# A two-layer vision tower with routed experts: the first layer's expert tiles go from 128 to 256 rows, and the output product is computed turned

## The chip, the core and the metric

One core of a Trainium2 chip. The metric is the device time of one execution in microseconds (us); lower is better.

## The reference

64 images of 3x96x96 become 36 tokens each of width D = 192 (shifted patches, layer norm, projection). Two layers follow, each an attention and a routed feed-forward. The change touches only the experts of the first layer:

```python
def _L0_ffn_ref(x, router_w, router_b, w1, b1, w2, b2, gamma, beta):
    B, N, D, E, K = (4, 1024, 192, 8, 2)          # H = 4 * D = 768
    logits = jnp.einsum('bnd,de->bne', x, router_w) + router_b
    topv, topi = jax.lax.top_k(logits, K)
    w = jax.nn.softmax(topv.astype(jnp.float32), axis=-1).astype(x.dtype)
    ...
    for e in range(E):
        h = jax.nn.gelu(jnp.einsum('bnd,dh->bnh', x, w1[e]) + b1[e], approximate=False)
        y_e = jnp.einsum('bnh,hd->bnd', h, w2[e]) + b2[e]
        out = out + y_e * we[..., e:e + 1]
    y = x + out
    ...
```

There are 64 x 36 = 2304 tokens, each goes to 2 of 8 experts, so 4608 rows pass through an expert. Everything is fp32.

## The kernel before

Tokens are handled in 22 groups of 108 (R = 108, NG = 22), in 11 pairs. The program is one list of instructions for each engine, written out by hand; engines wait for each other through counting semaphores (`wait_ge`, `then_inc`).

**Ahead of the experts.** While the attention of the first layer is worked off pair by pair, GpSimd scatters each token's row of ROW0 = 272 floats (192 features, the last 64 once more, gates and destinations) to its place in the DRAM table `rows_x0`, which has a region for each expert. When the counts are known (`s_tab0`), VectorE works out tables: which expert a tile belongs to (`etab0`) and at which row it starts (`rowtab0`). SyncE and ScalarE then write blocks of padding behind each expert's last row (`rows_x<-in_pad_c`, L624 and L1118, 8 copies from DRAM to DRAM of TS = 128 rows, 136 KB each), so that a tile may read beyond the end.

**The expert stage.** The number of tiles is fixed in the program, NT = (4608 - 8) // 128 + 8 = 43 tiles of 128 rows, whatever the counts are; spare tiles read padding. For tile t:
- SyncE loads 128 rows into one of NX0 = 4 buffers `xin0` (L635).
- TensorE turns them (`rows_in`, L2150, two transposes), VectorE copies the result to `xt0` (L1566).
- GpSimd copies the tile's slice of the first weight, 128x768, to a fixed place (`expert_weights0`, L828); VectorE copies the bias `b1c` (L1572), the folded rest of the weight, `w1hs` (L1575), the gates and the destinations (L1579, L1582).
- TensorE computes the hidden layer (`hidden`): 6 products with 128 rows of contraction (L2164) and 6 with 64 rows, which go in pairs to the two halves of the array (L2167). The weights stand still in the array and the 128 rows of the tile move through it. Results alternate between banks 1, 2 and 3, 4.
- ScalarE applies Gelu in 6 pieces of 128x128 (L1127).
- TensorE computes the output (`output`, L2176): 6 products in which the *hidden rows* stand still and the weight `w2_t`, 192 columns of it, moves. The expert is picked by an address in a register. The result has tokens on partitions.
- VectorE adds the bias `b2_t`, which is broadcast over partitions (L1589); ScalarE multiplies by the gate (`gated0`, L1134); GpSimd scatters the 128 rows to `rows_y0` (L839).

TensorE's order in turn t is: rows_in(t+2), hidden(t+1), output(t). An fp32 product appears in the trace as two MATMUL records, a transpose as one.

**After it.** SyncE waits until all rows have landed (L638), and loads them group by group (L642); VectorE adds them to the residual, norms them, and the second layer's attention begins (L2201, L2214). The second layer has experts of its own, which the change leaves alone.

Of the kernel before, what the change touches and what calls it, by code (L numbers as in the profile page):

```python
# [14 lines left out]
D = 192  # L15
# [17 lines left out]
TS = 128  # L33
H1, D1 = 12, 64
# [10 lines left out]
CAP1 = NTOK + TS  # L45
NT = (N_IMG * TOK * K0 - E0) // TS + E0
# [6 lines left out]
NX0 = 4  # L53
# [5 lines left out]
THR1 = -(-NTOK // TS)  # L59
LAST = (N_IMG * TOK) - (NG - 1) * R  # L60


def vit_tower(nc, x, tok_w, tok_g, tok_be, tok_b, tok_cnt,
              wqkv, bqkv, sel_w, sel_b, temp, wo, bo,
              rt_w, rt_b, w1, w1h, b1, w2, b2, gam, bet,
# [11 lines left out]
    with ExitStack() as ctx:  # L77
# [164 lines left out]
        assert w_at + 3 * F0 <= A1_END  # L242
        b1_t = sb("b1_t", [128, E0 * FB0])
        at2_[0] = 0
        w2_t = part([E0, FB0, D])
        xt0 = [part([2, TS]) for _ in range(2)]
        xin0 = [part([ROW0]) for _ in range(NX0)]
        scratch_at = at2_[0]
        hT0 = [part([FB0, TS]) for _ in range(2)]
        yt0 = [part([D]) for _ in range(4)]  # L250
        assert at2_[0] <= FREE2
        at2_[0] = scratch_at
        cnt0 = part([E0])
        tcmp0 = part([E0, THR1])
# [137 lines left out]
        s_b2 = sem("s_b2")  # L392
# [178 lines left out]

        def use_tables(act, func, n):

            act.activation(warm[0:1, n:n + 1], eps_t[0:1, :], func)

        @block.sync
        def _(sp):
# [39 lines left out]
            sp.dma_start(b2_t[:, :], b2).then_inc(s_b2, 16)  # L617
# [11 lines left out]
            for t in range(NT):  # L629
# [1969 lines left out]
```

## Time and profile before

| | us |
|---|---|
| three runs | 1122.87, 1132.3, 1139.31 |
| median | 1132.3 |
| the profiled execution, its own time | 1125.7 |
| the profiled execution, its span | 1123.9 |

The span runs from the first to the last instruction of the trace; 1.8 us of the execution's own time lie around it. Times inside the trace are counted from the span's start. TensorE is busy for 87% of the span; the mean granted clock is 0.89 of full speed.

### The profile page before, as it was taken

How to read it: one execution, taken by the hardware profiler on the slowest of the kernel's cores; microseconds unless marked ns; L12 is line 12 of the kernel's file. 1: busy time of each engine (PE TensorE's matmuls, PEld its weight loads, DVE VectorE, ACT ScalarE, POOL GpSimd, SP SyncE). 2: the span in 40 equal slices, each digit the busy share in tenths (PEclk: the TensorE clock that was granted, in tenths of full speed). 3: DMA queues.
4: the chain of work that ended last, by engine and by line, in shares of the span. 5: the costliest groups of instructions: out<-in, count | busy, mean ns of one | idle time of the engine just before them, and what ended most of it. 6: DMA issues, size and time to landing. Idle time of an engine off the chain costs nothing.

```text
span 1123.9 us, 23695 instructions
## 1 busy us (share of the span) xinstructions
PE 973.5 (87%) x6899; PEld 841.7 (75%) x6899; DVE 580.2 (52%) x2101; ACT 421.0 (37%) x1518; POOL 550.4 (49%) x892
## 2 busy tenths in 40 slices
PE   7799999998479999994899999999975636999995
PEld 3788888887369999993677788887864535888884
DVE  4556656664323332223566777676542123666658
ACT  1233223322124444442356665465641102444420
POOL 0235566656623344432322467777776473666620
PEclk9989778986579999997999999899986657999998
DMA  7323222332521111112000004200120024444446
GB/s 242 90 68 119 73 70 74 101 101 104 178 78 53 53 53 53 54 44 73 31 14 14 13 27 123 93 25 30 32 71 28 28 82 135 138 139 139 130 154 195
DMA packets 52296, 93.34 MB, mean 83 GB/s; under 512 B 13058, under 2 KB 37574, under 8 KB 51467
## 3 DMA queue, kind: packets, MB, share of 16 engines
q1 hardware_dynamic: 38636, 64.28, 19.1%
q0 software_dynamic: 13152, 26.09, 7.2%
q10 hardware_dynamic: 384, 1.48, 0.5%
q8 instruction: 60, 0.98, 0.4%
q14 instruction: 64, 0.52, 0.2%
HBM read 63.96 MB, written 33.72 MB: 87 GB/s over the span
## 4 chain that ended last, share of the span: by engine, by line
PE 67%; POOL 10%; DVE 8%; issue 6%; DMA 3%; ACT 3%; SPq 3%; ACTq 1%; DVEq 0%; POOLq 0%
PE ps L2176 8%; PE ps L1947 6%; PE ps L2164 5%; PE ps L2422 5%; POOL rows_x L950 5%; PE ps L2437 4%; PE ps L2214 3%; PE ps L2167 3%; PE ps L2237 2%; PE ps L2218 2%; PE ps L2411 2%; POOL arena L957 2%; PE ps L2262 2%; PE ps L2063 2%; ACT arena L1174 2%
## 5 line engine op out<-in xcount | busy, mean ns | idle before, releaser
L996 POOL DMA_INDIRECT rows_y<-arena,dst x87 | 84.0, 966 | 64.2 <-issue 40.9
L950 POOL DMA_INDIRECT rows_x<-arena,pos x88 | 88.9, 1010 | 27.6 <-issue 22.7
L1174 ACT ACTIVATE arena<-arena,nmx 108x108 f32<-108x108 f32 x264 | 97.5, 380 | 11.0 <-DVE nmx L1739 11.0
L1127 ACT ACTIVATE arena<-ps,b1c 128x128 f32<-128x128 f32 x258 | 71.2, 375 | 80.4 <-PE ps L2167 80.4
L839 POOL DMA_INDIRECT rows_y<-arena,dst x43 | 42.3, 984 | 120.0 <-DVE dst L1582 99.2
L2176 PE MATMUL ps<-arena 128*128 x516 | 95.1, 334 | 0.0
L2176 PEld LDWEIGHTS ps<-arena 128*128 128x128 f32 x516 | 82.7, 190 | 5.1
L1947 PE MATMUL ps<-arena 126*108 126x193 f32 x352 | 81.2, 390 | 1.4 <-DVE tmp L1409 1.4
L1589 DVE TENSOR_TENSOR arena<-ps,arena 128x192 f32<-128x192 f32 x43 | 15.4, 358 | 127.7 <-PE ps L2176 127.7
L1947 PEld LDWEIGHTS ps<-arena 126*108 126x108 f32 x352 | 70.4, 212 | 6.8 <-issue 5.0
L2422 PE MATMUL ps<-arena 96*128 (+1 forms) x348 | 73.0, 332 | 0.0
L957 POOL TENSOR_TENSOR arena<-arena,rden 108x432 f32<-108x432 f32 x66 | 58.0, 905 | 30.6 <-DVE rden L1753 30.6
L2164 PE MATMUL ps<-arena 128*128 128x128 f32 x516 | 66.0, 279 | 0.9 <-DVE arena L1575 0.9
L2164 PEld LDWEIGHTS ps<-arena 128*128 128x128 f32 x516 | 62.3, 195 | 1.3 <-issue 1.3
L2422 PEld LDWEIGHTS ps<-arena 96*128 96x128 f32 (+1 forms) x348 | 56.3, 195 | 0.0
L1734 DVE TENSOR_TENSOR arena<-ps,bmask 108x1296 f32<-108x1296 f32 x22 | 33.1, 1503 | 42.6 <-PE ps L2237 42.6
L762 POOL DMA_INDIRECT rows_x<-xr,pos x44 | 45.8, 1042 | 18.3 <-issue 10.1
L1174 ACT ACTIVATION_READ_ACCUMULATOR arena<-arena,nmx 108x1 f32 x264 | 51.8, 196 | 0.0
L1867 DVE COPY arena<-ps 96x256 f32<-96x256 f32 x87 | 36.6, 420 | 28.5 <-PE ps L2411 24.2
L2437 PE MATMUL ps<-arena 97*128 x174 | 51.1, 375 | 0.1
L2262 PE MATMUL ps<-wo_t,arena 128*108 128x192 f32 x264 | 50.7, 345 | 0.0
L2411 PE MATMUL ps<-ident,arena 128*96 128x128 f32 x174 | 34.6, 281 | 17.3 <-DMA arena<-rows_x 17.3
(301 smaller groups left out, 2323.5 us busy)
## 6 DMA issues: line engine op xcount, KB each, us to landing
arena<-rows_x SPq DMA_DIRECT2D x87, 112.0 KB
arena<-in_x SPq DMA_DIRECT2D x22, 425.2 KB
arena<-rows_y SPq DMA_DIRECT2D x21, 324.0 KB
arena<-rows_x SPq DMA_DIRECT2D x43, 136.0 KB, 2.3
arena<-in_w SPq DMA_DIRECT2D x8, 576.0 KB, 6.8
arena<-in_tok_w SPq DMA_DIRECT2D x4, 945.0 KB
yl<-rows_y SPq DMA_DIRECT2D x21, 162.0 KB
arena<-in_w SPq DMA_DIRECT2D x8, 384.0 KB, 5.7
```

Of the source, the lines that this page charges most:

```text
L950: pool.indirect_dma_start(rows_x1, bass.IndirectOffsetOnAxis(pos1[j % 4][0:n, s, k:k + 1], 0), xr[g % 8][0:n, :], None).then_inc(s_scat1[j ...
L957: pool.tensor_tensor(p, p, rden[g % 2][0:R, 4 * b:4 * b + 4].unsqueeze(2).broadcast_to([R, 4, R]), ALU.mult).then_inc(s_pn1, 1)
L996: pool.indirect_dma_start(rows_y1, bass.IndirectOffsetOnAxis(dst1[t % NO][:, :], 0), yt1[t % NO][:, :], None).then_inc(s_ys[t % NO], 16)
L1127: act.activation(hT0[t % 2][:, m, :], bank[1 + 2 * (t % 2) + m % 2][:, m // 2 * TS:(m // 2 + 1) * TS], ACT.Gelu, bias=b1c[t % 2][:, m:m + ...
L1174: ex = act.activation(p1[g % 2][0:R, head_at(n), :], sm[0:R, n, :], ACT.Exp, bias=nmx[g % 2][0:R, n:n + 1], accum_out=den[g % 2][0:R, head ...
L1947: pe.matmul(bank[s][0:R, 0:D + 1], xp[g % XB][0:KP, k, :], weff[0:KP, k, :], start=(k == 0), stop=(k == KB - 1))
L2164: pe.matmul(to(m), w1s[t % 2][:, m * 128:(m + 1) * 128], xt0[t % 2][:, 0, :], start=(m < 2), stop=False)
L2176: mm = pe.matmul(bank[5 + t % 2][:, 0:D], hT0[t % 2][:, m, :], w2_t[:, :, :, :].rearrange("p e m d -> p (e m d)")[:, bass.ds(e * (FB0 * D) ...
L2262: mm = pe.matmul(bank[7][0:R, 0:D], cT[g % 2][:, m, :], wo1_t[:, m, :], start=(m == 0), stop=(m == MB1 - 1))
L2411: tr = pe.transpose(bank[t % 2][0:HW, k * TS:(k + 1) * TS], xin1[t % NX][:, k * HW:(k + 1) * HW], ident[:, :])
L2422: mm = pe.matmul(bank[2 + t % 2][:, 0:FS], xt1[t % 2][0:HW + k, k, :], wgu_t[0:HW + k, :, :, :].rearrange("p e k f -> p (e k f)") [:, bass ...
L2437: pe.matmul(bank[6 + t % 2][:, 0:D], hT1[t % 2][0:F1 + 1, :], wd_t[0:F1 + 1, :, :].rearrange("p e d -> p (e d)")[:, bass.ds(e * D, D)], st ...
```

## The change

Tiles of the first layer's experts have TB = 256 rows, and there are NT = (4608 - 8) // 256 + 8 = 25 of them. Padding blocks, regions and the row tables follow; each padding copy has 256 rows, 272 KB. There are two buffers `xin0` instead of four, each for 256 rows. `rows_in` has 4 transposes. `hidden` streams 256 columns per product; all tiles use the same banks (`inner`), so each product waits for the Gelu pieces of the tile before, and ScalarE's pieces are 128x256.

The output is computed turned: GpSimd also copies the tile's slice of the second weight (128x1152, `output_weights0`) to a fixed place, 96 of its columns stand still in the array at a time and the 256 hidden rows move: 12 products of 256 columns into `bank[5]`, features on partitions. VectorE adds the bias, which now lies on partitions (`tile_out0`, 96x512). TensorE turns the result back with 4 transposes (`rows_back`), ScalarE applies the gate from the bank in two pieces (`gated0`), and GpSimd scatters two times 128 rows. TensorE's order in turn t is: rows_in(t+2), hidden(t+1), rows_back(t-1), output(t). The load of `b2_t` (768 KB) is gone.

```diff
@@ -31,6 +31,7 @@
+TB = 2 * TS
...
-CAP1 = NTOK + TS
-NT = (N_IMG * TOK * K0 - E0) // TS + E0
+CAP1 = NTOK + TB
+NT = (N_IMG * TOK * K0 - E0) // TB + E0
-NX0 = 4
+NX0 = 2
+THR0 = -(-NTOK // TB)
+B1W = FB0 + 2
-              rt_w, rt_b, w1, w1h, b1, w2, b2, gam, bet,
+              rt_w, rt_b, w1, w1h, b1, w2, gam, bet,
...
-        b2_t = arena0[:, 0:E0 * D]
-        yb0 = [arena0[:, (E0 + n) * D:(E0 + n + 1) * D] for n in range(2)]
-        gt0 = [sb(f"gt0_{n}", [128, 1]) for n in range(4)]
+        yt0 = [arena0[:, n * D:(n + 1) * D] for n in range(4)]
+        yT0 = [arena0[:, 4 * D + n * 2 * TB:4 * D + (n + 1) * 2 * TB].rearrange("p (k r) -> p k r", k=2) for n in range(2)]
+        gt0 = [sb(f"gt0_{n}", [128, 2]) for n in range(4)]
...
+        INNER = (0, 2, 1, 3, 4, 5)
+        def inner(m):
+            b, half = ((1, 0), (2, 0), (1, 1), (2, 1), (3, 0), (4, 0))[m]
+            return bank[b][:, half * TB:(half + 1) * TB]
...
-            sp.dma_start(b2_t[:, :], b2).then_inc(s_b2, 16)
-                sp.dma_start(rows_x0[bass.ds(row, TS), :], pad0_c[e, :, :]).then_inc(s_pad0, 16)
+                sp.dma_start(rows_x0[bass.ds(row, TB), :], pad0_c[e, :, :]).then_inc(s_pad0, 16)
...
-                row = sp.value_load(rowtab0[t:t + 1, 0:1], min_val=0, max_val=XROWS0 - TS)
-                sp.dma_start(xin0[t % NX0][:, :], rows_x0[bass.ds(row, TS), :]).then_inc(s_xi0[t % NX0], 16)
+                row = sp.value_load(rowtab0[t:t + 1, 0:1], min_val=0, max_val=XROWS0 - TB)
+                sp.dma_start(xin0[t % NX0], rows_x0[bass.ds(row, TB), :].rearrange("(j p) c -> p j c", j=2)
+                             ).then_inc(s_xi0[t % NX0], 16)
-                sp.wait_ge(s_ys0[n], 16 * ((NT - n + 3) // 4))
+                sp.wait_ge(s_ys0[n], 16 * ((2 * NT - n + 3) // 4))
...
                 if t >= 2:
                     pool.wait_ge(s_hp, t - 1)
                 pool.tensor_copy(w1s[t % 2], w1_t[:, bass.ds(e * F0, F0)]).then_inc(s_w1s, 1)
+                return e
+            def output_weights0(t, e):
+                if t >= 2:
+                    pool.wait_ge(s_yp, t - 1)
+                pool.tensor_copy(w2s[t % 2], w2_t[:, :, :, :].rearrange("p e m d -> p (e m d)")[:, bass.ds(e * (FB0 * D), FB0 * D)]
+                                 ).then_inc(s_w2s, 1)
+            def scatter0(t):
+                pool.wait_ge(s_dst0, t + 1)
+                for j in range(2):
+                    n = 2 * t + j
+                    pool.wait_ge(s_yt0, n + 1)
+                    pool.indirect_dma_start(rows_y0, bass.IndirectOffsetOnAxis(dst0[t % 4][:, j:j + 1], 0),
+                                            yt0[n % 4], None).then_inc(s_ys0[n % 4], 16)
             pool.wait_ge(s_tab0, TAB0)
             pool.wait_ge(s_w1, 16 * (E0 + 2))
-            expert_weights0(0)
-            expert_weights0(1)
+            pool.wait_ge(s_w2, 16 * E0)
+            experts = {0: expert_weights0(0)}
+            output_weights0(0, experts[0])
+            experts[1] = expert_weights0(1)
             for t in range(NT):
                 if t + 2 < NT:
-                    expert_weights0(t + 2)
-                pool.wait_ge(s_dst0, t + 1)
-                pool.wait_ge(s_yt0, t + 1)
-                pool.indirect_dma_start(rows_y0, bass.IndirectOffsetOnAxis(dst0[t % 4][:, :], 0),
-                                        yt0[t % 4][:, :], None).then_inc(s_ys0[t % 4], 16)
+                    experts[t + 2] = expert_weights0(t + 2)
+                if t + 1 < NT:
+                    output_weights0(t + 1, experts[t + 1])
+                if t:
+                    scatter0(t - 1)
+            scatter0(NT - 1)
             def spread_summed0(p):
                 pool.wait_ge(s_mvz, SPENT + p + 1)
...
                 act.wait_ge(s_b1c, t + 1)
                 if t >= 2:
                     act.wait_ge(s_yp, t - 1)
-                for m in range(FB0):
-                    act.activation(hT0[t % 2][:, m, :], bank[1 + 2 * (t % 2) + m % 2][:, m // 2 * TS:(m // 2 + 1) * TS], ACT.Gelu,
-                                   bias=b1c[t % 2][:, m:m + 1]).then_inc(s_hg, 1)
+                for m in INNER:
+                    act.activation(hT0[t % 2][:, m, :], inner(m), ACT.Gelu, bias=b1c[t % 4][:, m:m + 1]).then_inc(s_hg, 1)
             def gated0(t):
-                act.wait_ge(s_yb0, t + 1)
-                if t >= 4:
-                    act.wait_ge(s_ys0[t % 4], 16 * (t // 4))
-                act.activation(yt0[t % 4][:, :], yb0[t % 2][:, :], ACT.Copy, scale=gt0[t % 4][:, :]).then_inc(s_yt0, 1)
+                act.wait_ge(s_yq, t + 1)
+                act.wait_ge(s_gt0, t + 1)
+                for j in range(2):
+                    n = 2 * t + j
+                    if n >= 4:
+                        act.wait_ge(s_ys0[n % 4], 16 * (n // 4))
+                    act.activation(yt0[n % 4], bank[6][:, j * D:(j + 1) * D], ACT.Copy, scale=gt0[t % 4][:, j:j + 1]
+                                   ).then_inc(s_yt0, 1)
             for t in range(NT):
                 gelu(t)
-                if t >= 1:
-                    gated0(t - 1)
+                if t >= 2:
+                    gated0(t - 2)
+            gated0(NT - 2)
             gated0(NT - 1)
             act.wait_ge(s_w4, 5 * 16)
...
             def tile_expert0(t):
                 e = dve.value_load(etab0[t:t + 1, 0:1], min_val=0, max_val=E0 - 1)
-                if t >= 2:
-                    dve.wait_ge(s_hg, FB0 * (t - 1))
-                dve.tensor_copy(b1c[t % 2][:, :], b1_t[:, bass.ds(e * FB0, FB0)]).then_inc(s_b1c, 1)
+                if t >= 4:
+                    dve.wait_ge(s_hg, FB0 * (t - 3))
+                dve.tensor_copy(b1c[t % 4][:, :], b1_t[:, bass.ds(e * B1W, B1W)]).then_inc(s_b1c, 1)
                 if t >= 2:
                     dve.wait_ge(s_hp, t - 1)
                 dve.tensor_copy(w1hs[t % 2], w1h_t[:, bass.ds(e * (F0 // 2), F0 // 2)]).then_inc(s_w1hs, 1)
                 dve.wait_ge(s_xi0[t % NX0], 16 * (t // NX0 + 1))
                 if t >= 4:
-                    dve.wait_ge(s_yt0, t - 3)
-                dve.tensor_copy(gt0[t % 4][:, :], xin0[t % NX0][:, bass.ds(e + DX, 1)]).then_inc(s_gt0, 1)
+                    dve.wait_ge(s_yt0, 2 * (t - 3))
+                dve.tensor_copy(gt0[t % 4][:, :], xin0[t % NX0][:, :, bass.ds(e + DX, 1)].rearrange("p j c -> p (j c)")
+                                ).then_inc(s_gt0, 1)
                 if t >= 4:
-                    dve.wait_ge(s_ys0[t % 4], 16 * (t // 4))
-                dve.tensor_copy(dst0[t % 4][:, :], xin0[t % NX0][:, bass.ds(e + (DX + E0), 1)]).then_inc(s_dst0, 1)
-                return e
-
-            def tile_out0(t, e):
+                    for j in range(2):
+                        n = 2 * (t - 4) + j
+                        dve.wait_ge(s_ys0[n % 4], 16 * (n // 4 + 1))
+                dve.tensor_copy(dst0[t % 4][:, :], xin0[t % NX0][:, :, bass.ds(e + (DX + E0), 1)].rearrange("p j c -> p (j c)")
+                                ).then_inc(s_dst0, 1)
+            def tile_out0(t):
+                dve.wait_ge(s_yp, t + 1)
+                dve.wait_ge(s_b1c, t + 1)
                 if t >= 2:
-                    dve.wait_ge(s_yt0, t - 1)
-                dve.wait_ge(s_yp, t + 1)
-                dve.tensor_tensor(yb0[t % 2][:, :], bank[5 + t % 2][:, 0:D], b2_t[:, bass.ds(e * D, D)], ALU.add).then_inc(s_yb0, 1)
+                    dve.wait_ge(s_yq, t - 1)
+                dve.tensor_tensor(yT0[t % 2][0:HW, :, :], bank[5][0:HW, 0:2 * TB].rearrange("p (k r) -> p k r", k=2),
+                                  b1c[t % 4][0:HW, FB0:B1W].unsqueeze(2).broadcast_to([HW, 2, TB]), ALU.add).then_inc(s_yb0, 1)
             dve.wait_ge(s_w1, 16 * (E0 + 2))
-            experts = {}
             tile_rows0(0)
-            experts[0] = tile_expert0(0)
+            tile_expert0(0)
             tile_rows0(1)
-            experts[1] = tile_expert0(1)
+            tile_expert0(1)
             for t in range(NT):
                 if t + 2 < NT:
                     tile_rows0(t + 2)
-                    experts[t + 2] = tile_expert0(t + 2)
-                tile_out0(t, experts[t])
+                    tile_expert0(t + 2)
+                tile_out0(t)
             dve.wait_ge(s_w4, 5 * 16)
...
             pe.matmul(bank[4][:, 0:E0], ones[0:R, :], total0[NG % 3][0:R, :], start=True, stop=True).then_inc(s_cnt0, 1)

-            for k, w in enumerate((s_w1, s_w2)):
-                pe.wait_ge(w, 16 * (E0 + 2 * (1 - k)))
             pe.wait_ge(s_rv0, rv0(NP - 1, "key"))
             pe.wait_ge(s_tab0, TAB0)
-
-            def expert0(t):
-                return pe.value_load(etab0[t:t + 1, 0:1], min_val=0, max_val=E0 - 1)
             def rows_in(t):
                 pe.wait_ge(s_xi0[t % NX0], 16 * (t // NX0 + 1))
                 if t >= 2:
                     pe.wait_ge(s_tT, t - 1)
                 for k in range(2):
-                    tr = pe.transpose(bank[(0, 7)[t % 2]][:, k * TS:(k + 1) * TS], xin0[t % NX0][:, k * KA:(k + 1) * KA], ident[:, :])
+                    for j in range(2):
+                        tr = pe.transpose(bank[(0, 7)[t % 2]][:, k * TB + j * TS:k * TB + (j + 1) * TS],
+                                          xin0[t % NX0][:, j, k * KA:(k + 1) * KA], ident[:, :])
                 tr.then_inc(s_tTp, 1)
             def hidden(t):
                 pe.wait_ge(s_tT, t + 1)
                 pe.wait_ge(s_w1s, t + 1)
                 pe.wait_ge(s_w1hs, t + 1)
-                if t >= 2:
-                    pe.wait_ge(s_hg, FB0 * (t - 1))
-
-                def to(m):
-                    return bank[1 + 2 * (t % 2) + m % 2][:, m // 2 * TS:(m // 2 + 1) * TS]
-
                 for m in range(FB0):
-                    pe.matmul(to(m), w1s[t % 2][:, m * 128:(m + 1) * 128], xt0[t % 2][:, 0, :], start=(m < 2), stop=False)
+                    if t:
+                        pe.wait_ge(s_hg, FB0 * (t - 1) + (2, 4, 2, 4, 5, 6)[m])
+                    pe.matmul(inner(m), w1s[t % 2][:, m * 128:(m + 1) * 128], xt0[t % 2][:, 0, :], start=(m not in (2, 3)),
+                              stop=False)
                 for m in range(FB0):
                     of = slice(m % 2 * KH, (m % 2 + 1) * KH)
-                    mm = pe.matmul(to(m), w1hs[t % 2][of, m // 2 * 128:(m // 2 + 1) * 128], xt0[t % 2][of, 1, :],
-                                   start=False, stop=(m >= FB0 - 2))
+                    mm = pe.matmul(inner(m), w1hs[t % 2][of, m // 2 * 128:(m // 2 + 1) * 128], xt0[t % 2][of, 1, :],
+                                   start=False, stop=(m >= 2))
                 mm.then_inc(s_hp, 1)
-            def output(t, e):
-                if t >= 2:
-                    pe.wait_ge(s_yb0, t - 1)
-                for m in range(FB0):
-                    pe.wait_ge(s_hg, FB0 * t + m + 1)
-                    mm = pe.matmul(bank[5 + t % 2][:, 0:D], hT0[t % 2][:, m, :],
-                                   w2_t[:, :, :, :].rearrange("p e m d -> p (e m d)")[:, bass.ds(e * (FB0 * D) + m * D, D)],
-                                   start=(m == 0), stop=(m == FB0 - 1))
+            def output(t):
+                pe.wait_ge(s_w2s, t + 1)
+                if t:
+                    pe.wait_ge(s_yb0, t)
+                for n, m in enumerate(INNER):
+                    pe.wait_ge(s_hg, FB0 * t + n + 1)
+                    for k in range(2):
+                        mm = pe.matmul(bank[5][0:HW, k * TB:(k + 1) * TB], w2s[t % 2][:, m * D + k * HW:m * D + (k + 1) * HW],
+                                       hT0[t % 2][:, m, :], start=(n == 0 and k == 0), stop=(n == FB0 - 1 and k == 1))
                 mm.then_inc(s_yp, 1)
-            experts = {0: expert0(0), 1: expert0(1)}
+            def rows_back(t):
+                pe.wait_ge(s_yb0, t + 1)
+                if t:
+                    pe.wait_ge(s_yt0, 2 * t)
+                for j in range(2):
+                    for k in range(2):
+                        tr = pe.transpose(bank[6][:, j * D + k * HW:j * D + (k + 1) * HW], yT0[t % 2][0:HW, k, j * TS:(j + 1) * TS],
+                                          ident[0:HW, 0:HW])
+                tr.then_inc(s_yq, 1)
             rows_in(0)
             rows_in(1)
             hidden(0)
                     rows_in(t + 2)
                 if t + 1 < NT:
                     hidden(t + 1)
-                if t + 2 < NT:
-                    experts[t + 2] = expert0(t + 2)
-                output(t, experts[t])
+                if t:
+                    rows_back(t - 1)
+                output(t)
+            rows_back(NT - 1)
             pe.wait_ge(s_yb0, NT)
             pe.wait_ge(s_w4, 5 * 16)
```

## Rows read from the trace of the kernel before

**Rows 1.** The page's part 1, TensorE's row.
```profile
PE 973.5 (87%) x6899; PEld 841.7 (75%) x6899; DVE 580.2 (52%) x2101; ACT 421.0 (37%) x1518; POOL 550.4 (49%) x892
```

**Rows 2.** Busy time by stretch: expert stage's first tiles, then its run.
```profile
core 0: us, PE busy (x) PEld busy (x) DVE busy (x) ACT busy (x) POOL busy (x), PEclk, DMA share, GB/s
318.70:325.60 6.90, 6.90 (x51) 6.31 (x51) 1.98 (x10) 1.65 (x6) 0.83 (x1) 0.70 0.19 55
325.60:420.00 94.40, 94.40 (x782) 89.12 (x781) 27.72 (x123) 43.98 (x147) 36.42 (x40) 1.00 0.18 54
420.00:511.00 91.00, 91.00 (x758) 85.76 (x757) 26.59 (x120) 42.12 (x140) 36.41 (x40) 1.00 0.16 48
```

**Rows 3.** The chain that ended last, one tile: start, us, what.
```profile
327.81 0.22 PE ps L2150 x2
328.02 1.34 PE ps L2164 x12
329.37 0.87 PE ps L2167 x12
330.23 2.15 PE ps L2176 x12
332.38 0.22 PE ps L2150 x2
```

**Rows 4.** Waits, 318 to 517: us in total, times, longest.
```profile
DVE arena L1589 <- PE ps L2176: 126.1, 42, 4.0
ACT arena L1127 <- PE ps L2167: 80.4, 43, 21.8
PE ps L2164 <- DVE arena L1575: 0.9, 1, 0.9
```

**Rows 5.** Timeline of TensorE, one tile: start, us to last record's end.
```profile
487.74 0.38 PE L2150 MATMUL ps<-ident,arena 128*128 128x128 f32 x2
487.96 1.50 PE L2164 MATMUL ps<-arena 128*128 128x128 f32 x12
489.39 0.94 PE L2167 MATMUL ps<-arena 64*128 64x128 f32 x12
490.26 2.22 PE L2176 MATMUL ps<-arena 128*128 x12
```

**Rows 6.** Single lines: duration ns min/median/max, first and last start, forms (stationary, moving).
```profile
L2164 PE MATMUL ps<-arena x516: 272/275/553, 318.7 to 511.8; 128*128 128x128 f32 x172
L2176 PE MATMUL ps<-arena x516: 326/326/430, 325.6 to 516.8; 128*128 x172
L2000 PE MATMUL ps<-xT,wqkv_t x88: 343/346/568, 46.6 to 261.5; 96*96 96x216 f32 x44, 97*96 97x216 f32 x44
L2214 PE MATMUL ps<-xT,arena x144: 346/346/729, 534.9 to 807.0; 128*128 128x216 f32 x144
L2225 PE MATMUL ps<-arena,xT x48: 486/486/573, 545.3 to 823.6; 128*108 128x384 f32 x48
```

**Rows 7.** Timeline of TensorE: four transposes of 108 columns.
```profile
547.60 0.59 PE L2201 MATMUL ps<-ident,xn 108*128 108x108 f32 x4
```

**Rows 8.** Timeline of ScalarE and GpSimd in the same tile.
```profile
490.38 1.66 ACT L1127 ACTIVATE arena<-ps,b1c 128x128 f32<-128x128 f32 x6 [1.41 <-PE ps L2167]
...
490.71 0.84 POOL L828 COPY arena<-arena 128x768 f32 x1
```

**Rows 9.** Single lines of ScalarE and VectorE, by width.
```profile
L1127 ACT ACTIVATE arena<-ps,b1c x258: 358/372/394, 323.2 to 514.3; 128x128 f32<-128x128 f32 x129
...
L1154 ACT ACTIVATE arena<-ps x33: 525/530/538, 539.8 to 796.0; 128x432 f32<-128x432 f32 x33
...
L1566 DVE COPY arena<-ps x43: 411/414/425, 317.0 to 506.7; 128x256 f32<-128x256 f32 x43
```

**Rows 10.** The chain at the stage's beginning.
```profile
309.33 3.85 DMA rows_x<-in_pad_c
...
313.96 2.18 DMA arena<-rows_x
...
318.70 2.90 PE ps L2164 x12
321.60 1.48 PE ps L2167 x12
```

**Rows 11.** Busy time while the padding is written.
```profile
306.00:312.00 6.00, 0.00 (x0) 0.00 (x0) 0.00 (x0) 0.00 (x0) 4.92 (x6) 0.50 0.74 235
```

**Rows 12.** The chain at the stage's end.
```profile
517.29 0.37 DVE arena L1589
...
517.68 0.46 ACT arena L1134
...
518.19 0.71 issue
518.90 2.35 DMA rows_y<-arena,dst
```

More of the change, by code:

```diff
@@ L241, in vit_tower @@
         w1hs = [arena1[:, w_at + 2 * F0 + n * F0 // 2:w_at + 2 * F0 + (n + 1) * F0 // 2] for n in range(2)]
-        assert w_at + 3 * F0 <= A1_END
-        b1_t = sb("b1_t", [128, E0 * FB0])
+        w2_at = w_at + 3 * F0
+        assert w2_at + FB0 * D <= A1_END
+        w2s = [wqkv_t[:, :, :].rearrange("p k d -> p (k d)"), arena1[:, w2_at:w2_at + FB0 * D]]
+        b1_t = sb("b1_t", [128, E0 * B1W])
         at2_[0] = 0
         w2_t = part([E0, FB0, D])
-        xt0 = [part([2, TS]) for _ in range(2)]
-        xin0 = [part([ROW0]) for _ in range(NX0)]
+        xin0 = [part([2, ROW0]) for _ in range(NX0)]
         scratch_at = at2_[0]
-        hT0 = [part([FB0, TS]) for _ in range(2)]
-        yt0 = [part([D]) for _ in range(4)]
+        hT0 = [part([FB0, TB]) for _ in range(2)]
         assert at2_[0] <= FREE2
+        at2_[0] = FREE2 + 3 * A1 + 8 * 128 + A1 // 2
+        xt0 = [part([2, TB]) for _ in range(2)]
+        assert at2_[0] <= 18560
         at2_[0] = scratch_at
         cnt0 = part([E0])
-        tcmp0 = part([E0, THR1])
+        tcmp0 = part([E0, THR0])
         tiles0 = part([E0])
@@ L263, in vit_tower @@
         assert at2_[0] <= scratch_at + 2 * F0
-        b2_t = arena0[:, 0:E0 * D]
-        yb0 = [arena0[:, (E0 + n) * D:(E0 + n + 1) * D] for n in range(2)]
-        b1c = slots("b1c", [128, FB0])
-        gt0 = [sb(f"gt0_{n}", [128, 1]) for n in range(4)]
-        dst0 = [sb(f"dst0_{n}", [128, 1], u32) for n in range(4)]
+        yt0 = [arena0[:, n * D:(n + 1) * D] for n in range(4)]
+        yT0 = [arena0[:, 4 * D + n * 2 * TB:4 * D + (n + 1) * 2 * TB].rearrange("p (k r) -> p k r", k=2) for n in range(2)]
+        b1c = [sb(f"b1c_{n}", [128, B1W]) for n in range(4)]
+        gt0 = [sb(f"gt0_{n}", [128, 2]) for n in range(4)]
+        dst0 = [sb(f"dst0_{n}", [128, 2], u32) for n in range(4)]
         rows_x0 = nc.dram_tensor("rows_x0", (XROWS0, ROW0), fp32).ap()
-        rows_y0 = nc.dram_tensor("rows_y0", (NTOK * K0 + 2 * E0 * TS, D), fp32).ap()
-        assert 2 * E0 * CAP1 > (E0 * CAP1 + E0 * TS) and 16 * E0 >= NT
+        rows_y0 = nc.dram_tensor("rows_y0", (NTOK * K0 + 2 * E0 * TB, D), fp32).ap()
+        assert 2 * E0 * CAP1 > (E0 * CAP1 + E0 * TB) and 16 * E0 >= NT
         yl0 = [sb(f"yl0_{n}", [128, K0 * D]) for n in range(4)]
@@ L1117, in _ @@
                 row = act.value_load(padtab0[0:1, e:e + 1], min_val=0, max_val=1 + E0 * CAP1)
-                act.dma_start(rows_x0[bass.ds(row, TS), :], pad0_c[e, :, :]).then_inc(s_pad0, 16)
+                act.dma_start(rows_x0[bass.ds(row, TB), :], pad0_c[e, :, :]).then_inc(s_pad0, 16)
             act.wait_ge(s_tab0, TAB0)
@@ L2563 @@
     wqkh1 = wqkh1.reshape(2 * KH, 8 * 128)
+    b12 = np.zeros((128, E0, B1W), np.float32)
+    b12[:, :, 0:FB0] = a["L0_ffn_b1"].reshape(E0, FB0, 128).transpose(2, 0, 1)
+    b12[0:HW, :, FB0:] = a["L0_ffn_b2"].reshape(E0, 2, HW).transpose(2, 0, 1)
     arrays = dict(
```

24 lines of the change are left out of this document (12 added, 12 removed).

## The prediction

> **What bounds the kernel now.** I read the page's shares first: TensorE is busy for 87% of the span, no other engine for more than 52% [rows 1]. A share over the whole span says nothing of one stage, so next comes the busy time by stretch. From 325.6 to 511.0 us TensorE is busy in every microsecond, with the granted clock at 1.00, which is 2.4 GHz; VectorE has 54 of 185 us, ScalarE 86, GpSimd 73 [rows 2]. That is the expert stage which the change rebuilds. The chain of work that ended last says whether the busy time also sets the end: it runs through TensorE alone, in a pattern of 0.22 + 1.34 + 0.87 + 2.15 us that begins anew after 332.38 - 327.81 = 4.57 us [rows 3]. 43 tiles of it are 196.7 us; from the first hidden product (318.70) to the end of the last output product (517.09, where the chain's VectorE step begins 0.2 later) there are 198.4. The waits say the same from the other side: VectorE waits 126 us for L2176 and ScalarE 80 us for L2167, while TensorE waits for another engine once, 0.9 us [rows 4]. So in this stage only TensorE's own work counts, and the question is whether a tile of 256 rows costs it less than two of 128.
>
> **The price of one record.** A busy TensorE may still be limited by loading weights rather than by streaming, and the two give opposite answers here. Durations settle it. A record with 192 moving columns takes 326 ns, one with 384 takes 486: 160 ns for 192 more, 0.833 ns a column, two cycles at 2.4 GHz. 216 columns fit (346 ns), and with a stationary part of only 96 columns it is still 346 ns [rows 6]: narrow weights are no cheaper. Records overlap, so what counts is the distance between starts. For 12 records in 2.22 us, less the last one's 0.326 and one switch of 0.10, it is (2.22 - 0.43) / 11 = 0.163 us with 192 columns; for L2164 it is (1.50 - 0.275) / 11 = 0.111 us with 128 [rows 5, 6]. Columns at 0.833 ns give 0.160 and 0.107, so a fixed 3 to 5 ns is left and streaming is the limit at both widths. The 64-row products L2167 run two at a time: 12 records in about six steps of 0.111. What a tile has beyond these is 4.57 - (2 x 0.108 + 12 x 0.111 + 6 x 0.111 + 12 x 0.163) = 0.40 us, four switches between full-height and half-height products at 0.1 each.
> A record of 256 columns is in no row. From 192 columns it is 0.163 + 64 x 0.000833 = 0.216 us; the bound below is twice 0.107, 0.213, above twice 0.111, 0.223.
>
> **A tile of 256 rows on TensorE.**
> - rows_in: 4 transposes at 0.108 = 0.43.
> - hidden, full height: 12 records at 0.216 = 2.59. Two old tiles took 24 x 0.111 = 2.67, so almost nothing is gained.
> - hidden, half height: 6 steps at 0.216 = 1.30, against 1.34.
> - output: 12 products instead of 6 each for two tiles, that is 24 records at 0.216 = 5.18, against 24 x 0.163 = 3.91. This is the main loss, 1.27 us for 256 rows: the old form streams 6 x 192 x 2 = 2304 columns, the new one 12 x 256 = 3072, since only 96 of the array's 128 columns hold weights.
> - rows_back, new: 4 transposes. Those of 108 columns start every (0.59 - 0.256 - 0.06) / 3 = 0.09 us [rows 7], so 0.36; above, 0.44 at the 128-column distance.
> - switches: 0.40, and perhaps 0.05 to 0.2 more around the 96-row transposes; I take 0.45.
> The sum is 10.31 us, from 10.1 to 10.6. Two old tiles took 9.15.
>
> **The number of tiles.** It is fixed in the program: 43 x 128 = 5504 rows become 25 x 256 = 6400, 16% more rows for 4608 useful ones. 25 x 10.31 = 257.7 against 196.7: +61.0 us, from +56 to +68. Of this some 30 us are the added rows (7 half tiles at 4.6) and 30 the dearer tile.
>
> **What covers the rest.** Turn by turn nothing else comes near 10.3 us. ScalarE's Gelu pieces start every (1.66 - 0.37) / 5 = 0.26 us [rows 8]; 128 more columns at about 0.8 ns (530 ns for 432 columns against 372 for 128 is 0.5 [rows 9], and I keep some room) make 0.36, 2.2 us for six, and two gates about 0.8. gelu(t) starts when hidden(t) ends and has rows_back(t-2), output(t-1) and rows_in(t+2), 6.0 us, before hidden(t+1) asks for its banks: 3.8 us of room. GpSimd copies 768 columns in 0.84 us [rows 8], so 1152 in 1.25, and with two scatters at some 1.3 us each it has 4.9 us of work. What is queued behind its new wait on the output product is one scatter, whose rows are needed at the stage's end alone. VectorE's 512-column copy and bias addition take about 0.64 each (414 ns for 256 columns, 0.875 ns a column [rows 9]). Two input buffers look scarce, but the load for tile t+4 is issued some 3 us into turn t, behind the destinations of tile t+2, and is needed in turn t+2, 17 us later; before, such a load took 2.2 us to land [rows 10]. If one of these covers were gone, its excess over the room would come back 25 times.
>
> **The beginning.** Between the tables and the first tile lies the padding. The last copy lands 3.85 us after its issue [rows 10]; from 306 to 312 us the DMA engines are at 0.74 of their time and move 235 GB/s [rows 11], for 1.1 MB of padding and 0.5 MB of rows. The padding doubles. 1.1 MB more at 235 GB/s are 4.7 us; at 318 GB/s (235 / 0.74) into the free quarter of those 6 us it is 2.0. I take 3.6. The first load has twice the bytes: 0.6 us more, from 0 to 2.2 [rows 10]. Two more transposes at half clock 0.45, a wider copy 0.2. Together +4.9, from 2.6 to 7.5.
> The first hidden products run at 1.2 GHz: 2.90 + 1.48 us against 1.34 + 0.87, 2.2 us lost [rows 3, 10]. The granted clock of those first 7 us is 0.70 [rows 2]. The first products are longer now, so I take 2.6. New is that hidden(1) follows hidden(0) at once and waits for its Gelu pieces: 4 to 6 pieces less what TensorE does meanwhile, 1.2 us, once. The two rows_in of the start and the last rows_back are outside the stretch. So it becomes 257.7 + 2.6 + 1.2 - 0.87 - 0.36 = 260.3 against 198.4: +61.9.
>
> **The end.** After the last product the chain has 0.37 + 0.46 + 0.71 + 2.35 us of steps [rows 12]. New: the addition 0.3 longer, four transposes with their end and a wait 0.65, and a second scatter behind the first 1.26: +2.2, from 1.5 to 4. The removed load of 768 KB and its wait were over long before the tables, and I count them at nothing; a gain there would need the load to hold up a scatter, and the chain shows only compute then. After the stage all goes on as before; where the clock rises there may differ by 2 or 3 us either way.
>
> **Sum.** 61.9 + 4.9 + 2.2 = +69.0 us. Against the profiled execution that is 1125.7 + 69 = 1194.7. The median of the runs is 6.6 us above that execution, and the runs span 16 us, so I put the forecast at 1197.
>
> **The rivals.**
> *A wide record is cheap (the other side: faster).* If the stage were limited by something paid once for each record, 42 steps at the 128-column distance of 0.111 and 1.24 us of transposes and switches would make 5.9 us a tile, 148 us in all, and the result 1125.7 - 49 + 8 = 1085 us. For it speaks that TensorE loads weights in 75% of the span [rows 1]. Against it speak the three widths [rows 6]. Break-even is (196.7 - 9) / 25 = 7.5 us a tile, 0.149 us a record; a record of only 192 columns already takes 0.163.
> The Trainium skill has a rule on this side ("TensorE: Matmul & The Clock Gate", section "Back-to-back issue gap"): in a sustained stream of weight loads and matmuls it states 81 ns at 128 columns and 131 ns at 512, far from four times as much. By it an estimate for 256 columns is 1.2 times the 128-column price, and the change would gain some 17 us. The trace disagrees: from 192 to 384 columns the duration grows by the full 0.833 ns a column [rows 6].
> *The new order puts Gelu into TensorE's path (slower still).* All tiles share one set of banks. Should hidden(t+1) have to wait in each turn for the Gelu of tile t, six pieces, 2.2 us a turn, 55 us in all: 1197 + 55 = 1252. It decides when ScalarE has over 3.8 us beyond its 2.2 between two hidden groups; its gates take 0.8 and come after.
> *Something gives part of it back.* A product's 96 columns leave room in the array, and switches may vanish under longer streams: 0.5 us a tile is 12 us, 1182, inside my range. To come within 2% it would need 47 us, 1.9 us a tile, and no row has a term of that size other than the columns themselves.
>
> **How the numbers follow.** My forecast has 0.88, the cheap record 0.03, Gelu in the path 0.06, a gift of over 45 us 0.03. About 2% is what a measurement of this kernel can tell from no change. So faster by over 2% has 0.03, within 2% 0.03, slower 0.94. The range takes the tile's 10.1 to 10.6 us (-5, +7), the beginning (-2, +3), the end (-1, +2), 3 us behind the stage and 8 for where a median may fall among runs: 1174 to 1218.
>
> **What the new profile should show.** The chain in the stage again TensorE alone, with a period of 10.3 us. L2176's successor 24 records a tile, 0.216 us apart, of about 379 ns. L2164's successor 2.6 us. No wait of TensorE for ScalarE after the second tile. The first hidden product at about 323.6 instead of 318.7, the stage's last product near 584. I am wrong if records of 256 columns start less than 0.2 us apart, if TensorE idles in each turn, or if the padding takes over 8 us more.

## The result

The changed kernel is slower: 1191.9 us (median of 4 runs, 1185.3 to 1199.6) against 1133.9 us (4 runs, 1122.9 to 1139.3). The ratio is 1.053 with a 95% interval of 1.042 to 1.063. Its profiled execution took 1185.3 us, with a span of 1183.3; that is 59.4 us more than the span before, and the landmarks below add up to it. One run of all that follow, 1168.9 us in the first experiment, was in a slower state at a lower granted clock and stands in no median and no ratio.

### The profile page after: what moved, and what is told of

It is laid out like the page before. It is cut to its first block, busy times and chain, and to the rows that moved or that the text cites. A ratio compares the mean times of both kernels' runs of the same rounds, so it can differ in the third digit from the quotient of the medians.

```text
span 1183.3 us, 22176 instructions
## 1 busy us (share of the span) xinstructions
PE 1023.7 (87%) x6665; PEld 846.7 (72%) x6665; DVE 578.0 (49%) x1993; ACT 404.0 (34%) x1417; POOL 570.1 (48%) x906
## 4 chain that ended last, share of the span: by engine, by line
PE 70%; POOL 11%; DVE 7%; issue 5%; DMA 3%; ACT 3%; SPq 1%; POOLq 0%; DVEq 0%; ACTq 0%
PE ps L2211 11%; PE ps L2196 6%; PE ps L1986 6%; PE ps L2466 5%; POOL rows_x L982 4%; PE ps L2481 4%; PE ps L2258 3%; PE ps L2200 3%; PE ps L2281 2%; PE ps L2262 2%; POOL arena L989 2%; PE ps L2455 2%; PE ps L2306 2%; PE ps L2102 2%; PE ps L2039 1%
## 5 line engine op out<-in xcount | busy, mean ns | idle before, releaser
L1159 ACT ACTIVATE arena<-ps,b1c 128x256 f32<-128x256 f32 x150 | 57.5, 482 | 197.4 <-PE ps L2200 197.4
L856 POOL DMA_INDIRECT rows_y<-arena,dst x50 | 48.9, 977 | 153.4 <-ACT arena L1168 145.7
L1028 POOL DMA_INDIRECT rows_y<-arena,dst x87 | 84.5, 972 | 64.0 <-issue 42.4
L1628 DVE TENSOR_TENSOR arena<-ps,b1c 96x512 f32<-96x512 f32 x25 | 17.2, 687 | 195.9 <-PE ps L2211 195.9
L989 POOL TENSOR_TENSOR arena<-arena,rden 108x432 f32<-108x432 f32 x66 | 58.1, 906 | 30.6 <-DVE rden L1792 30.6
L2196 PE MATMUL ps<-arena 128*128 128x256 f32 x300 | 71.2, 388 | 0.8 <-POOL arena L842 0.5
L2211 PE MATMUL ps<-arena,wqkv_t 128*96 128x256 f32 x312 | 69.6, 379 | 0.0
L2211 PE MATMUL ps<-arena 128*96 128x256 f32 x288 | 64.1, 379 | 0.0
L2196 PEld LDWEIGHTS ps<-arena 128*128 128x128 f32 x300 | 56.4, 195 | 8.8 <-issue 1.4
L2211 PEld LDWEIGHTS ps<-arena,wqkv_t 128*96 128x96 f32 x312 | 49.8, 163 | 15.5 <-issue 0.3
L2211 PEld LDWEIGHTS ps<-arena 128*96 128x96 f32 x288 | 46.0, 163 | 14.0
L776 POOL DMA_INDIRECT rows_x<-xr,pos x44 | 45.5, 1034 | 18.4 <-issue 10.1
```

The costliest lines, as they stand in the source:

```text
L776: pool.indirect_dma_start(rows_x0, bass.IndirectOffsetOnAxis(pos0[r % 2][0:n, s, k:k + 1], 0), xr0[g % 4][0:n, :], None).then_inc(s_scat0[ ...
L856: pool.indirect_dma_start(rows_y0, bass.IndirectOffsetOnAxis(dst0[t % 4][:, j:j + 1], 0), yt0[n % 4], None).then_inc(s_ys0[n % 4], 16)
L989: pool.tensor_tensor(p, p, rden[g % 2][0:R, 4 * b:4 * b + 4].unsqueeze(2).broadcast_to([R, 4, R]), ALU.mult).then_inc(s_pn1, 1)
L1028: pool.indirect_dma_start(rows_y1, bass.IndirectOffsetOnAxis(dst1[t % NO][:, :], 0), yt1[t % NO][:, :], None).then_inc(s_ys[t % NO], 16)
L1159: act.activation(hT0[t % 2][:, m, :], inner(m), ACT.Gelu, bias=b1c[t % 4][:, m:m + 1]).then_inc(s_hg, 1)
L2196: pe.matmul(inner(m), w1s[t % 2][:, m * 128:(m + 1) * 128], xt0[t % 2][:, 0, :], start=(m not in (2, 3)), stop=False)
```

## The profile after

TensorE's share of the whole span is the same 87% as in [rows 1], although it works 50 us longer.

```profile
PE 1023.7 (87%) x6665; PEld 846.7 (72%) x6665; DVE 578.0 (49%) x1993; ACT 404.0 (34%) x1417; POOL 570.1 (48%) x906
```

By stretch, the expert stage of the changed kernel answers to [rows 2]: TensorE is idle for 0.5 us while the second tile starts and has no gap after it, and the clock is again 1.00. The columns are those of [rows 2].

```profile
322.00:420.00 98.00, 97.51 (x535) 75.21 (x535) 22.27 (x59) 29.02 (x81) 34.53 (x36) 1.00 0.16 45
420.00:560.00 140.00, 140.00 (x768) 108.46 (x768) 30.45 (x79) 39.42 (x109) 53.46 (x55) 1.00 0.14 42
```

The chain shows one tile of 256 rows; it answers to [rows 3]. L2185 turns the rows in, L2196 and L2200 are the hidden layer, L2221 turns the result back, L2211 is the output.

```profile
342.62 0.44 PE ps L2185 x4
343.06 2.59 PE ps L2196 x12
345.65 1.50 PE ps L2200 x12
347.15 0.48 PE ps L2221 x4
347.62 5.18 PE ps L2211 x24
352.81 0.44 PE ps L2185 x4
```

The period is 352.81 - 342.62 = 10.19 us. Two tiles before took 9.15. The hidden layer at full height has 2.59 for 2 x 1.34, at half height 1.50 for 2 x 0.87, the output 5.18 for 2 x 2.15, and 0.48 is new. 24 output records in 5.18 us are 0.216 each. A duration of a record confirms the width:

```profile
L2211 PE MATMUL ps<-arena,wqkv_t x312: 377/379/457, 327.0 to 572.4; 128*96 128x256 f32 x156
```

379 ns is what 326 ns at 192 columns [rows 6] and 64 more at 0.833 ns make, with 96 stationary columns as much as with 128: L2196, which has 128, also shows 379.

The waits in the stage (total, times, longest) answer to [rows 4]. The engines that read TensorE's results wait for it 25 times, once a tile. TensorE itself waits four times, always at the stage's two ends: L2221 twice for VectorE's bias addition in the last two turnings back, and L2196 twice in the first two tiles.

```profile
ACT arena L1159 <- PE ps L2200: 197.4, 25, 27.2
DVE arena L1628 <- PE ps L2211: 195.9, 25, 9.1
PE ps L2221 <- DVE arena L1628: 1.6, 2, 0.8
PE ps L2196 <- POOL arena L842: 0.5, 1, 0.5
PE ps L2196 <- DVE arena L1610: 0.3, 1, 0.3
```

The chain at the stage's beginning, which answers to [rows 10]:

```profile
309.45 2.68 DMA arena<-rows_x
...
312.26 1.10 PE ps L2185 x4
...
315.17 4.77 PE ps L2196 x12
319.94 1.52 PE ps L2200 x12
...
322.52 3.06 PE ps L2196 x12
```

The second tile's hidden products begin at 322.52, behind a wait of 0.5 us that the profile puts down to GpSimd. But GpSimd had copied this tile's weights by 305.8 us. What the program has the products wait for at that point (`s_hg`) is two Gelu pieces of the first tile, and ScalarE is at work on them:

```profile
321.54 2.30 ACT L1159 ACTIVATE arena<-ps,b1c 128x256 f32<-128x256 f32 x6 [27.21 <-PE ps L2200]
```

And at its end, which answers to [rows 12]. The first two lines are the last-but-one tile's bias and turning back, on which the last output product has to wait.

```profile
566.33 0.70 DVE arena L1628
...
567.07 0.55 PE ps L2221 x4
567.62 5.20 PE ps L2211 x24
...
572.84 0.70 DVE arena L1628
...
573.59 0.56 PE ps L2221 x4
...
574.17 0.74 ACT arena L1168 x2
...
575.35 0.97 POOL rows_y L856
...
576.63 2.33 DMA rows_y<-arena,dst
```

To see how late the stage begins, one needs a landmark that both kernels have: VectorE's first table step, the padding positions (`padtab`), and the first tile's load. The timeline has them in the kernel before:

```profile
303.86 0.14 DVE L1539 CAST padtab<-ps 1x8 int32<-1x8 f32 x1
313.96 5.87 SPq L635 DMA_DIRECT2D arena<-rows_x  x5
```

and in the changed one:

```profile
296.73 0.14 DVE L1575 CAST padtab<-ps 1x8 int32<-1x8 f32 x1
309.45 8.13 SPq L648 DMA_DIRECT2D arena<-rows_x  x4
```

With these and the chains, the 59.4 us of the spans are split without a remainder (all in us; but for the first row, each stretch begins where the one above ends):

| stretch | before | after | difference |
|---|---|---|---|
| span's start to the first table step | 303.86 | 296.73 | -7.1 |
| to the first hidden product | 14.84 | 18.44 | +3.6 |
| to the end of the last output product | 198.4 | 257.65 | +59.3 |
| to the last scatter's landing | 4.2 | 6.1 | +2.0 |
| to the span's end | 602.6 | 604.3 | +1.7 |

## Experiments

The theory is that of the prediction: TensorE's streamed columns set the stage, one part of the loss being the form of the output, the other the added rows. The rivals are a price by record, the new waits, and a loss that lies in one part alone. The first two experiments do one part of the change each; with the kernel before and the changed one they make a square.

**Wide tiles, old output.** From the changed kernel, with the bias, the gates and the load of `b2_t` put back to suit it (not shown):

```diff
-                for n, m in enumerate(INNER):
-                    pe.wait_ge(s_hg, FB0 * t + n + 1)
-                    for k in range(2):
-                        mm = pe.matmul(bank[5][0:HW, k * TB:(k + 1) * TB], w2s[t % 2][:, m * D + k * HW:m * D + (k + 1) * HW],
-                                       hT0[t % 2][:, m, :], ...)
+                for j in range(2):
+                    for n, m in enumerate(INNER):
+                        pe.wait_ge(s_hg, FB0 * t + n + 1)
+                        mm = pe.matmul(bank[5 + t % 2][:, j * D:(j + 1) * D], hT0[t % 2][:, m, j * TS:(j + 1) * TS],
+                                       w2s[t % 2][:, m * D:(m + 1) * D], start=(n == 0), stop=(n == FB0 - 1))
...
-                    rows_back(t - 1)
```

> Tiles of 256 rows as in the changed kernel, but the output product as before (hidden rows stand still, 192 weight columns move, bias on columns, no turning back). Theory (TensorE's streamed columns set the stage): period 0.44 + 2.59 + 1.50 + 4.10 = 8.6 us, 25 tiles 216 us, 19 more than before; with 3.6 at the beginning and 1.5 at the end +24 us, ratio 1.021. Rival (the loss is the added rows alone, a wide record costs what two narrow ones cost in every form): 25 x 9.15 = 229, +37 us, 1.033. Rival (the loss is all in the turned output): no slower than before, 1.00.

Measured: 1150.4 us (median of 3 runs), ratio to the kernel before 1.020 (1.011 to 1.030). The chain of this kernel has

```profile
342.06 4.10 PE ps L2216 x24
346.15 0.44 PE ps L2190 x4
346.59 2.59 PE ps L2201 x12
349.18 1.50 PE ps L2205 x12
350.68 4.10 PE ps L2216 x24
```

a period of 350.68 - 342.06 = 8.62 us, 25 of them 215.5, 18.8 more than 196.7. Per row the wide tile is cheaper here (8.62 against 9.15 for 256 rows), and the 16% more rows turn that into a loss. Both rivals fail: by the first the period would be 9.15 us, and by the second there would be no loss, while the whole interval lies above 1. Whether the loss reaches 2% is open.

**Narrow tiles, turned output.** The changed kernel with 128-row tiles:

```diff
-TB = 2 * TS
+NJ = 1
+TB = NJ * TS
-NX0 = 2
+NX0 = 4
...
-                for j in range(2):
+                for j in range(NJ):
```

> Tiles of 128 rows (43 of them, four input buffers), with the turned output of the changed kernel and its order of work. Theory: period 0.22 + 1.34 + 0.87 + 24 x 0.1115 + two transposes 0.18 + switches 0.2 to 0.3 = 5.3 to 5.4 us, 43 of them 231 us, +34 us, ratio 1.03. Rival (new waits for Gelu, for the copied output weights and for the bias cause the loss): TensorE idles in each turn, over 6 us a tile, +60 us or more, since the cover is half as long. Rival (the form is free, rows are all): 1.00.

Measured: 1162.8 us (4 runs), ratio 1.029 (1.022 to 1.036). Its chain:

```profile
355.15 0.22 PE ps L2186 x2
355.37 1.34 PE ps L2197 x12
356.71 0.87 PE ps L2201 x12
357.57 0.32 PE ps L2222 x2
357.89 2.62 PE ps L2212 x24
360.51 0.22 PE ps L2186 x2
```

The period is 5.36 us, with no idle time of TensorE in it, so the new waits cost nothing even with half the cover: the rival of over 6 us a tile is refuted, and so is the one that the form is free. 43 x 5.36 = 230.5, +33.8. The output has 2.62 + 0.32 us for 2.15. So the two parts have 18.8 and 33.8 us in the stage, together 52.6; the change has 25 x 10.19 - 196.7 = 58.1, since the dearer form is also paid for the added rows (33.8 x 6400 / 5504 = 39.3, and 39.3 + 18.8 = 58.1).

**Gelu twice.** The changed kernel with every piece also computed into spare space:

```diff
                 for m in INNER:
+                    act.activation(spare[m][:, :], inner(m), ACT.Gelu, bias=b1c[t % 4][:, m:m + 1])
                     act.activation(hT0[t % 2][:, m, :], inner(m), ACT.Gelu, bias=b1c[t % 4][:, m:m + 1]).then_inc(s_hg, 1)
```

> The changed kernel with every Gelu piece computed a second time into spare space, which doubles ScalarE's work between two groups of hidden products (2.3 us more a tile). Theory: 3.8 us of room, so the period stays 10.19 us and the time that of the changed kernel, 1185 to 1200. Rival (TensorE waits for Gelu in each turn): +2.3 us a tile, 57 us, about 1245.

Measured: 1191.7 us in one run, where the changed kernel has 1185.3 to 1199.6. Busy time from 400 to 500 us, first of the changed kernel, then of this one:

```profile
400.00:500.00 100.00, 100.00 (x551) 77.36 (x550) 22.82 (x60) 27.36 (x77) 38.73 (x40) 1.00 0.16 46
```

```profile
400.00:500.00 100.00, 100.00 (x553) 77.47 (x552) 41.95 (x60) 49.51 (x136) 38.65 (x40) 1.00 0.17 49
```

ScalarE's column goes from 27 to 50 us and TensorE's stays at 100. The period stays too, 10.18 us in this kernel's chain:

```profile
400.29 0.44 PE ps L2187 x4
...
410.47 0.44 PE ps L2187 x4
```

So in the steady part of the stage Gelu is covered, with at least the added 2.2 us a tile to spare. VectorE's column grows from 23 to 42 us through one instruction: the copy of two gate columns shows 2254 ns in mean instead of 156, and its work is the same. That may be time in which it stands behind ScalarE's gates, which no run shows; the period shows that it delays nobody.

**Padding of 256 rows in the kernel before.**

```diff
+TB = 2 * TS
-CAP1 = NTOK + TS
+CAP1 = NTOK + TB
...
-                sp.dma_start(rows_x0[bass.ds(row, TS), :], pad0_c[e, :, :]).then_inc(s_pad0, 16)
+                sp.dma_start(rows_x0[bass.ds(row, TB), :], pad0_c[e, :, :]).then_inc(s_pad0, 16)
```

> The kernel before with padding blocks of 256 rows instead of 128, nothing else. Theory (the doubled padding makes the later beginning): the first tile's load is issued 12.7 us after the first table step instead of 10.1, the stage keeps 4.57 us a tile, the total grows by 2 to 4 us, which is under what the times can tell. Rival (the scatters' landing or the larger tile loads make it): still 10.1 us.

Measured: 1124.1 us in one run. The landmarks:

```profile
294.29 0.14 DVE L1540 CAST padtab<-ps 1x8 int32<-1x8 f32 x1
307.12 12.85 SPq L636 DMA_DIRECT2D arena<-rows_x  x7
```

12.83 us between them, as in the changed kernel (12.72), against 10.10 before. In the other kernels with 128-row padding the stretch is 10.2 (narrow tiles, turned), 9.7 and 10.1 (the two below), in the other two with 256-row padding 12.3 and 12.3. So the padding accounts for some 2 to 3 us of the later beginning, 2.2 to 2.7 when each is held against the kernel before. It need not be the padding itself that lands last: in the chain of the kernel before it is [rows 10], and in this experiment's too, but in the changed kernel's chain it is GpSimd's last scatter of rows, on its way at the same time (6.39 us from issue to landing). The one run cannot tell a difference of 2 to 4 us in the total; the stretch between the landmarks can.

**Two tiles at a time.** The sum of the prediction had left 0.40 us a tile for switches between full-height and half-height products. If that reading holds, there should be a version that is faster than both kernels. From the kernel before, on TensorE (with more buffers for hidden rows, biases, gates and destinations, and the other engines in the same order by pairs):

```diff
-                for m in range(FB0):
-                    pe.matmul(to(m), w1s[t % 2][...], xt0[t % 2][:, 0, :], start=(m < 2), stop=False)
-                for m in range(FB0):
-                    ...
-                    mm = pe.matmul(to(m), w1hs[t % 2][...], xt0[t % 2][of, 1, :], ...)
+                for t in pair(p):
+                    for m in range(FB0):
+                        pe.matmul(to(t, m), w1s[t % 2][...], xt0[t % 2][:, 0, :], start=(m < 2), stop=False)
+                for t in pair(p):
+                    for m in range(FB0):
+                        ...
+                        mm = pe.matmul(to(t, m), w1hs[t % 2][...], xt0[t % 2][of, 1, :], ...)
```

> The kernel before (128-row tiles, old output form), with two tiles taken together on TensorE: full-height hidden products of both, then half-height products of both, then the outputs of both; more buffers for what lies between. Nothing else. Theory (a tile of the kernel before has 4.17 us of streaming and 0.40 us of switches between full-height and half-height weights, and a pair shares the switches): 8.75 us a pair instead of 9.15, 21.5 pairs, 8.6 us less, about 1 us of it given back at the beginning; ratio 0.993, at the edge of what the times can tell, so the period decides. Rival (the 0.40 us are a fixed cost of each tile, or Gelu and the gates of two tiles in a row hold TensorE up): 9.15 us a pair or more, 1.00 or above.

Measured: 1124.4 us (12 runs) against 1127.8 (17 runs), ratio 0.9957 (0.9928 to 0.9986). The gain is small but the whole interval lies below 1. The period missed: the chain has

```profile
348.00 0.59 PE ps L2161 x4
348.58 0.12 issue
348.71 4.16 PE ps L2188 x24
352.87 2.68 PE ps L2174 x24
355.55 1.54 PE ps L2179 x24
```

9.07 us a pair. The half-height group and the outputs gave back 0.34 us (1.54 for 2 x 0.87, 4.16 for 2 x 2.15), and the rows turned in (0.59 for 2 x 0.22) and an issue gap of 0.12 took 0.27 of it. What is left, 0.08 us in 21.5 pairs, is 1.7 us, at the small end of the interval (1.6 to 8.1 us).

**The same with the registers loaded earlier.** The gap stands behind two loads of a register on TensorE's sequencer, the part of the engine that reads its instructions (duration in ns, as in [rows 6]):

```profile
L2154 PEldq TENSOR_LOAD <-etab x43: 298/310/496, 307.1 to 507.0; - x43
```


```diff
+                for t in pair(p + 1):
+                    experts[t] = expert0(t)
                 if p + 1 < PT:
                     hidden(p + 1)
                 for t in pair(p + 2):
                     rows_in(t)
-                for t in pair(p + 1):
-                    experts[t] = expert0(t)
```

> The paired kernel again, with the two register loads that pick the output's expert moved from just ahead of the outputs to ahead of the hidden products. In the paired kernel's trace a pair takes 9.07 us: the half-height group and the outputs gave back 0.34 us of switches, but the turning of rows takes 0.59 instead of 0.44 and 0.1 us of issue stands ahead of the outputs, right behind two register loads on TensorE's sequencer. Theory (the sequencer is late with the outputs' first instructions because of the loads): 8.75 to 8.8 us a pair, 21.5 pairs, 6 us less than the paired kernel, ratio to the kernel before 0.990. Rival (the 0.25 us are a switch of their own, or ScalarE's and VectorE's hand-over): still 9.07 us, 0.996.

Measured: 1117.4 us (8 runs) against 1129.6 (13 runs), ratio 0.990 (0.987 to 0.994), the fastest version. 21.5 pairs at 0.44 us less are 9.5 us, inside the interval (7 to 15 us). Its chain:

```profile
349.94 2.68 PE ps L2174 x24
352.62 1.54 PE ps L2179 x24
354.16 0.59 PE ps L2161 x4
354.75 3.90 PE ps L2188 x24
```

8.71 us a pair. The issue gap is gone, and 24 output records take 3.90, which is 0.163 each and nothing beside. The rows still take 0.59, so the expected 8.75 came about in another way than thought: 0.15 us of switch stay, at the rows instead of the outputs, and what the early loads gave back is the 0.26 us of the outputs plus the 0.12 of issue.

## Why the prediction was right, and where its terms missed

The forecast was 1197 (1174 to 1218) and the time 1191.9; against the profiled executions it was +69.0, and +59.6 came. The mechanism was the one named. That the median fell within 5 us of the forecast is in part luck: the four runs scatter over 14 us, and the step from one profiled execution to the other is 9.4 us short. Step by step:

**TensorE alone bounds the stage:** shown. No gap once the second tile runs; doubled Gelu left the period at 10.18 us, and with half the cover TensorE still had no idle time.

**The price of a 256-column record, 0.216 us:** shown, 5.18 / 24 = 0.216. The same number comes out of the Trainium skill ("TensorE: Matmul & The Clock Gate", section "Back-to-back issue gap"): its formula for an isolated matmul at the full clock is columns / 2.4 plus 2.5 ns, and if a record streams its 256 columns twice, an estimate by it is 216 ns. By that formula, the trace agrees. The other statement in that section of the Trainium skill, 81 ns at 128 columns and 131 at 512 in a sustained stream, would have made the wide tiles cheap; here records of 128, 192 and 256 columns start 0.111, 0.163 and 0.216 us apart, nearly in proportion.

**A tile at 10.31 us:** 10.19. The streaming terms hold to 0.01. What missed is the sum of turning back and switches: 0.81 was taken, and 10.19 - (0.43 + 2.59 + 1.30 + 5.18) = 0.69 is left. 25 x 0.12 = 3.0 us too much.

**Half of the loss from rows, half from the form:** the split was 30 and 30. Counted in the prediction's way, 7 half tiles at 4.57 are 32.0 us and the dearer tile is 25 x (10.19 - 9.15) = 26.0, together the 58.1 but for rounding. But this is not what each part of the change costs when it is made alone. The square gives 18.8 us to wide tiles and 33.8 to the form, with 5.5 that need both: wide tiles cost less than their added rows, because they save 0.53 us for 256 rows (8.62 against 9.15), and the prediction had set that saving off against the form without saying so.

**The stage as a whole, +61.9:** +59.3. The 3.0 us above make most of the difference. The start of the stage held what was named: the first products at the lower clock lost 2.2 us for 2.6 taken (4.77 + 1.52 against 2.59 + 1.50), and the wait for Gelu cost about 1.0 for 1.2 (0.49 idle, then 3.06 against 2.59). One wait was not foreseen and costs 0.8. In the last turn there is no hidden group between output and turning back, so TensorE waits for VectorE's bias addition: from 566.3 to 567.1. The prediction had looked at the last turning back only.

**The beginning, +4.9:** +3.6. Padding 2.6 for 3.6 taken; the first load 0.5 for 0.6; the transposes, the wider copy and the steps between them 0.5 for 0.65.

**The end, +2.2:** +2.0, in the steps that were named.

**Ahead of the stage, nothing; behind it, 2 or 3 us either way:** -7.1 and +1.7. The -7.1 is the largest miss; with it the first hidden product comes at 315.2 us instead of 323.6, and the stage's last ends at 572.8 instead of near 584. The first table step comes at these times in the eight profiled kernels:

| kernel | first table step, us | of it at half clock, us |
|---|---|---|
| before | 303.9 | 100.5 |
| changed | 296.7 | 90.3 |
| padding of 256 rows | 294.3 | 83.4 |
| wide, old output | 303.0 | 100.0 |
| narrow, turned | 307.9 | 110.3 |
| Gelu twice | 301.9 | 96.5 |
| pairs; pairs with early loads | 305.0; 302.8 | 103.1; 103.3 |

TensorE has the same 1664 records up to there in all of them. The changed kernel and its relative, Gelu twice, have the same program up to there on every engine, and yet 296.7 and 301.9. So the 7.1 us are not shown to be the change's doing, and most of them go with the clock. From 20 to 290 us the two earliest kernels have a mean granted clock of 0.85, the others 0.83 or 0.84. The second column says the same in us: how long the granted clock stood at 1.2 GHz instead of 2.4 before the landmark. Half of that time is an estimate of what it costs against the full clock, if TensorE sets the pace throughout. With it taken off, the eight times lie between 251.2 and 253.7 us, 2.5 us apart instead of 13.6. The changed kernel had 10.2 us less at half clock than the kernel before, by this estimate 5.1 of the 7.1 us. What decides the clock there was not tried and stays open. With the 7.1 left out, +66.5 stands against the forecast of +69.0. The medians, +58.0, cannot settle which is nearer, as the kernel before alone has medians from 1125.8 to 1133.9 in its four groups of runs.

**The rivals.** The cheap record is refuted by the widths, Gelu in the path of every turn by its doubling. The gift of 0.5 us a tile was 0.12.

## What to carry to other kernels

Where TensorE is busy in every microsecond at full clock, as here, count what it streams: columns times products, for both operand orders, and with the padding that the tile size brings. For 256 rows an output of 192 features is 2304 columns with the rows standing still, and 3072 with the weights standing still in two pieces of 96: a record takes as long with 96 columns standing still as with 128. Before enlarging tiles, look at what lies between the records: here keeping products of one height together, and register loads away from short groups, gained 1%, while the larger tile lost, 5% with the turned output and about 2% with the old one.

## What was not expected of the hardware

- A change between products of full and of half height costs TensorE about 0.1 us in each of the first two distances between records behind it; with two changes a tile, that is four places (in the kernel before 205 and 207 ns for 112, then 202 for 112 and 266 for 163). Grouped by pairs, and with the register loads out of the way, a pair has 8.71 us instead of 9.15.
- Two register loads on TensorE's sequencer (each 0.3 us and more) just ahead of a group cost 0.36 us a pair (9.07 against 8.71). In one pair they hold the sequencer, with the steps that go with them, from 410.44 to 411.87 us; the four transposes that stand ahead of the outputs start at 411.38, and the first output record only at 412.14. Moved ahead of the hidden products, which last 4.2 us, they cost nothing.
- One and the same stretch of TensorE's program took 294 to 308 us in eight profiled executions on a single core. Between 83 and 110 us of it passed at half the clock; with half of that taken off, the eight differ by 2.5 us.
